# Experts' numbers held in TensorE's registers, and one wait at the top of its step

## Chip, cores and metric

The kernel runs on 1 core of one Trainium2 chip. The metric is the device time of one execution in microseconds (us). TensorE (PE) multiplies, VectorE (DVE), ScalarE (ACT) and GpSimd (POOL) do the elementwise work, SyncE (SP) issues loads. Every engine has an instruction stream of its own, and streams meet only in semaphores.

## What is computed

One decoder layer over 8 sequences of 256 tokens with 256 features: a retention block, a cross attention with 16 heads, and a mixture of 8 experts of which each token takes 2. The change lies in the last part:

```python
logits = jnp.einsum('btd,de->bte', x, gate_w)
probs = jax.nn.softmax(logits, axis=-1)
expert_weights, expert_indices = jax.lax.top_k(probs, TOP_K)       # TOP_K = 2
...
for i in range(E):                                                  # E = 8, D = 256, F = 1024
    wi = jnp.where(expert_indices == i, expert_weights, 0.0).sum(-1)
    h = jax.nn.silu(jnp.einsum('btd,df->btf', x, w1[i])) * jnp.einsum('btd,df->btf', x, w3[i])
    out = out + jnp.einsum('btf,fd->btd', h, w2[i]) * wi[..., None]
```

## The kernel before

The eight sequences go through attention and gating first, pipelined over three stages. Each token's row is scattered to the region of each of its two experts in a table of rows in memory. Then come the experts: the rows are cut into 39 slots (SLOTS) of 128 rows, each of one expert, and every slot is worked by TensorE in three pieces:

- `hidden_products` (L991), the ups: 96 f16 matmuls 128x128, made by `up` (L965, matmul L976). Each f32 value is split into a high and a low f16 half, so a product takes three matmuls. Two results, `u_ps` and `v2_ps`.
- `x_rows` (L954): two transposes (L958) that bring a slot's rows into the form which the ups need.
- `down` (L980): 24 f16 matmuls 128x256 (L987), result `y_ps`.

The step of slot sl (`expert_step`, L1009) runs ahead: it makes the ups of slot sl + 2 (LAG = 2), transposes the rows of slot sl + 4 (XLEAD = 4) and makes the downs of slot sl. 36 steps run in a loop that is unrolled three times (PE_UNROLL), the last three are written out.

The weights of two experts lie in `wsplit` side by side, and which half a slot uses follows from its expert's number. `expert_count` (L961) reads that number from a table that VectorE computed (`value_load`, L963); the sequencer then takes it modulo 2 and branches to one of two copies of the products. A step reads the table twice, once for sl + 2 and once for sl.

The other engines on a slot: for the ups, ScalarE takes silu of `u_ps` (L593), VectorE multiplies it with `v2_ps` into `h` (`hidden`, L1339), ScalarE rounds `h` to its high half (L600), VectorE subtracts for the low half (L1343, `hT_lo`). For the rows, ScalarE rounds the transposed rows (`round_x`, L585) and VectorE makes the low half (`rest_of_x`, L1330), which counts `xT_lo` up by one for each slot. Both engines work in a fixed order. VectorE's `expert_step` (L1364): the subtraction for a new expert's down weights if one begins (L1219), `hidden` of sl + 2, the two subtractions for a new expert's up weights if one begins there (L1219), the low half of `h`, the low half of the rows of sl + 4, and at last the scaling of the downs' result (L1380). ScalarE's order is the same in kind: weights, silu, weights, rounding of `h`, rounding of the rows.

TensorE's waits in a step of before, in order: `up_split`, `xT_lo` >= sl + 3, `h`, `su`, then the ups; `xT_lo` >= sl + 4, the loaded rows, then the transposes; the table, `down_split`, `hT_lo`, `yw`, then the downs.

Of the kernel before, what the change touches and what calls it, by code (L numbers as in the profile page):

```python
# [38 lines left out]
SLOTS = TOPK * N // P + NE - 1  # L39
UNROLL = 6  # L40
TURNS = 3
LAG = 2
XLEAD = 4
UP_PARTS = 2
PE_UNROLL = 3
# [51 lines left out]
def build(nc, x, ctx, pos, w_q, w_k, w_v, wq, wk, wv, wo, wo_b, gate_w, w1, w3, w2, out):  # L97
# [3 lines left out]
    with ExitStack() as stack:  # L101
# [139 lines left out]
        S = sems  # L241
# [419 lines left out]
        def _(pe):  # L661
# [292 lines left out]
            def x_rows(k, count):  # L954

                pe.wait_ge(loaded[k % XBUFS], count)
                for kb in range(KB):
                    last = nc.tensor.transpose(ring[3][:, kb * P:(kb + 1) * P], xrec[k % XBUFS][:, kb * P:(kb + 1) * P], ident[:])  # L958
                last.then_inc(S["xT_ps"], 1)

            def expert_count(sl):  # L961

                return pe.snap(pe.to_reg(pe.value_load(tab_count[0:1, bass.ds(sl, 1)], min_val=1, max_val=NE)))  # L963

            def up(k, mat, off, name):  # L965

                r = ring[(2 * k + mat) % TURNS]
                xs_hi, xs_lo = xT[k % TURNS][:, 0], xT[k % TURNS][:, 1]  # L970
                for f in range(FB):
                    for kb in range(KB):
                        at = mat * KB * F + kb * F + f * P
                        w_hi, w_lo = wsplit[:, off + at:off + at + P], wsplit[:, off + WSIZE + at:off + WSIZE + at + P]
                        for n, (w, rows_) in enumerate(((w_hi, xs_hi), (w_hi, xs_lo), (w_lo, xs_hi))):
                            last = nc.tensor.matmul(r[:, f * P:(f + 1) * P], w, rows_[:, kb, :],  # L976
                                                    start=(kb == 0 and n == 0), stop=(kb == KB - 1 and n == 2))
                last.then_inc(S[name], 1)

            def down(k, off):  # L980

                h_hi, h_lo = hT[k % TURNS][:, 0], hT[k % TURNS][:, 1]
                for f in range(FB):
                    at = 2 * KB * F + f * D
                    w_hi, w_lo = wsplit[:, off + at:off + at + D], wsplit[:, off + WSIZE + at:off + WSIZE + at + D]
                    for n, (rows_, w) in enumerate(((h_hi, w_hi), (h_hi, w_lo), (h_lo, w_hi))):
                        last = nc.tensor.matmul(ring[3][:, BANK:BANK + D], rows_[:, f, :], w,  # L987
                                                start=(f == 0 and n == 0), stop=(f == FB - 1 and n == 2))
                last.then_inc(S["y_ps"], 1)

            def hidden_products(sl, k, count):  # L991

                pe.wait_ge(S["up_split"], count * UP_PARTS)

                pe.wait_ge(S["xT_lo"], sl + 1)


                pe.wait_ge(S["h"], sl - 1)
                pe.wait_ge(S["su"], sl)

                buffer = pe.snap(pe.to_reg(count % 2))
                with pe.If_eq(pe.to_reg(buffer), 1):
                    up(k, 0, 0, "u_ps")
                    up(k, 1, 0, "v2_ps")
                with pe.If_ne(pe.to_reg(buffer), 1):
                    up(k, 0, 2 * WSIZE, "u_ps")
                    up(k, 1, 2 * WSIZE, "v2_ps")

            def expert_step(sl, k, loads):  # L1009

                if k < SLOTS - LAG:
                    hidden_products(sl + LAG, k + LAG, expert_count(sl + LAG))
                if k < SLOTS - XLEAD:

                    pe.wait_ge(S["xT_lo"], sl + XLEAD)
                    x_rows(k + XLEAD, loads)

                count = expert_count(sl)
                pe.wait_ge(S["down_split"], count)
                pe.wait_ge(S["hT_lo"], sl + 1)  # L1020

                pe.wait_ge(S["yw"], sl)
                buffer = pe.snap(pe.to_reg(count % 2))
                with pe.If_eq(pe.to_reg(buffer), 1):
                    down(k, 0)
                with pe.If_ne(pe.to_reg(buffer), 1):
                    down(k, 2 * WSIZE)
# [8 lines left out]
            pe.wait_ge(S["xT_lo"], 2)  # L1036
            x_rows(2, 16)
            pe.wait_ge(S["tab"], 1)
            hidden_products(1, 1, expert_count(1))
            pe.wait_ge(S["xT_lo"], 3)  # L1040
            x_rows(3, 2 * 16)
            with pe.Fori(0, LOOPED // PE_UNROLL) as it:
                for k in range(PE_UNROLL):
                    expert_step(it * PE_UNROLL + k, k, 16 * it + 16 * ((k + XLEAD) // XBUFS + 1))
            for sl in range(LOOPED, SLOTS):
                expert_step(sl, sl, 16 * ((sl + XLEAD) // XBUFS + 1))
# [379 lines left out]
```

## Time and profile before

| | |
|---|---|
| three runs | 741.01 us median (737.81 to 748.36) |
| the profiled execution | 737.28 us, of which the span is 735.7 us |
| granted TensorE clock, mean over the span | 0.944 of full speed |
| PE busy | 633.8 us (86%) |
| DVE busy | 433.7 us (59%) |
| ACT busy | 276.7 us (38%) |
| POOL busy | 213.5 us (29%) |

The span runs from the first to the last instruction. Busy times are sums over the whole span, in which the attention part fills about the first half and the experts the second. A matmul's end is modelled and matmuls overlap, so TensorE's holes are read from the order of time, not from its busy share.

### The profile page before, as it was taken

The numbers are of one execution on the slowest core, as the hardware profiler recorded it, in microseconds if no ns is written. First come the engines' busy times: TensorE is split into PE (matmuls) and PEld (weight loads), VectorE is DVE, ScalarE is ACT, GpSimd is POOL, SyncE is SP. The second block draws the span as 40 slices with busy tenths as digits, with TensorE's granted clock in tenths as the row PEclk, the third lists the DMA queues.
The fourth block names the chain that finished last, engine by engine and source line by source line (L and its number), as shares of the span: only waits on it lengthen the run. The fifth ranks groups of instructions, "written<-read, shape, count | busy, mean of one in ns | idle before, by whom it ended". The sixth has DMA issues, their size and how long they took to land.

```text
span 735.7 us, 20210 instructions
## 1 busy us (share of the span) xinstructions
PE 633.8 (86%) x7760; PEld 518.1 (70%) x7761; DVE 433.7 (59%) x817; ACT 276.7 (38%) x322; POOL 213.5 (29%) x267
## 2 busy tenths in 40 slices
PE   4779998989898989884178999999999999999993
PEld 3556766666666666542167888898888889889892
DVE  7255878678786878847535553735447354643331
ACT  2325453435344444630043433425343252522220
POOL 5102234343424252434211132222222223222222
PEclk9979999999999999966579999999999999999999
DMA  8300010101010000004414251434315243112110
GB/s 268 105 0 31 1 45 30 44 31 43 29 43 29 14 29 14 29 16 140 158 46 178 61 174 33 138 86 127 98 34 175 49 136 90 28 27 33 29 27 9
DMA packets 32197, 49.18 MB, mean 67 GB/s; under 512 B 4289, under 2 KB 25665, under 8 KB 32161
## 3 DMA queue, kind: packets, MB, share of 16 engines
q1 hardware_dynamic: 20192, 31.87, 12.5%
q0 software_dynamic: 9216, 14.19, 9.4%
q10 hardware_dynamic: 2752, 2.63, 1.0%
q8 instruction: 23, 0.38, 0.2%
q14 instruction: 14, 0.11, 0.0%
HBM read 36.93 MB, written 12.67 MB: 67 GB/s over the span
## 4 chain that ended last, share of the span: by engine, by line
PE 64%; DVE 15%; issue 7%; ACT 4%; POOL 4%; DMA 3%; SPq 1%; DVEq 1%; ACTq 0%; POOLq 0%
PE psum L976 25%; PE psum L987 14%; PE psum L714 5%; PE psum L804 5%; DVE m L1163 3%; POOL xs L414 3%; DVE wsplit L1219 2%; DVE rden L1170 2%; PE psum L782 2%; PE psum L787 2%; PE psum L700 2%; PE psum L751 1%; PE psum L705 1%; PE psum L845 1%; ACT wsplit L519 1%
## 5 line engine op out<-in xcount | busy, mean ns | idle before, releaser
L976 PE MATMUL psum<-v,wsplit 128*128 128x128 f16 x2496 | 145.5, 220 | 0.3 <-issue 0.3
L976 PEld LDWEIGHTS psum<-v,wsplit 128*128 128x128 f16 x2496 | 142.9, 99 | 1.8 <-issue 0.8
L1339 DVE TENSOR_TENSOR est<-psum,est 128x1024 f32<-128x1024 f32 x39 | 47.7, 1223 | 115.1 <-PE psum L976 114.9
L439 POOL DMA_INDIRECT out_dram<-x,meta x39 | 62.0, 1590 | 130.6 <-DVE x L1380 122.7
L987 PE MATMUL psum<-wsplit,KS 128*128 128x256 f16 x624 | 72.5, 273 | 11.3 <-issue 7.6
L593 ACT ACTIVATE est<-psum 128x1024 f32<-128x1024 f32 x39 | 39.9, 1024 | 105.2 <-PE psum L976 105.2
L976 PE MATMUL psum<-xn,wsplit 128*128 128x128 f16 x1248 | 73.7, 221 | 2.7 <-issue 1.6
L987 PEld LDWEIGHTS psum<-wsplit,KS 128*128 128x128 f16 x624 | 58.9, 98 | 23.8 <-issue 17.3
L976 PEld LDWEIGHTS psum<-xn,wsplit 128*128 128x128 f16 x1248 | 71.5, 99 | 5.5 <-issue 5.2
L1219 DVE SCALAR_TENSOR_TENSOR wsplit<-raw_w,wsplit 128x2048 f32 (+1 forms) x24 | 54.2, 2289 | 21.8 <-ACT wsplit L519 14.9
L433 POOL DMA_DIRECT2D xrec<-xs x41 | 23.7, 578 | 144.3 <-issue 137.4
L1163 DVE TENSOR_REDUCE m<-psum 128x4 bf16<-128x1024 f32 (+1 forms) x48 | 57.1, 1215 | 5.8 <-PE psum L770 5.7
L329 POOL TENSOR_SCALAR_AFFINE_SELECT wsplit<-wsplit 128x512 f32<-128x512 f32 (+1 forms) x48 | 40.6, 852 | 45.0 <-ACT wsplit L495 45.0
L495 ACT ACTIVATE wsplit<-psum 128x1024 f32<-128x1024 f32 x48 | 48.1, 1020 | 11.3 <-PE psum L787 10.1
L600 ACT ACTIVATE KS<-est 128x1024 f16<-128x1024 f32 x26 | 27.4, 1053 | 59.8 <-DVE est L1339 59.8
L519 ACT ACTIVATE wsplit<-raw_w 128x2048 f32 (+1 forms) x24 | 44.9, 1905 | 11.9 <-PE psum L987 9.1
L414 POOL DMA_INDIRECT xs<-rec_,dest_i x32 | 35.9, 1122 | 38.0 <-DVE dest_i L1212 30.7
L1343 DVE TENSOR_TENSOR KS<-est,KS 128x1024 f16<-128x1024 f32 x26 | 31.8, 1223 | 22.5 <-ACT KS L600 22.5
L368 POOL TENSOR_SCALAR ve<-ag 128x2 f32<-128x2 f32 x24 | 5.4, 224 | 128.0 <-DVE ag L1122 127.8
L987 PE MATMUL psum<-wsplit,QS 128*128 128x256 f16 x312 | 36.2, 273 | 5.5 <-issue 3.7
L804 PE MATMUL psum<-wsplit,vpad 128*32 128x128 f32 (+1 forms) x512 | 35.4, 340 | 4.3 <-ACT wsplit L495 4.1
L987 PEld LDWEIGHTS psum<-wsplit,QS 128*128 128x128 f16 x312 | 29.5, 98 | 11.8 <-issue 8.5
(213 smaller groups left out, 1003.9 us busy)
## 6 DMA issues: line engine op xcount, KB each, us to landing
raw_w<-in_L_ffn_w_dram SPq DMA_DIRECT2D x24, 1024.0 KB, 5.3
xrec<-xs POOLq DMA_DIRECT2D x42, 130.0 KB, 2.4
cin<-in_ctx_dram SPq DMA_DIRECT2D x8, 256.0 KB, 2.7
xin<-in_x_dram SPq DMA_DIRECT2D x8, 256.0 KB, 2.9
out_dram<-x ACTq DMA_DIRECT2D x8, 256.0 KB, 2.2
out_dram<-x,meta POOLq DMA_INDIRECT x39, 3.8
xs<-padrec ACTq DMA_DIRECT2D x4, 130.0 KB
xs<-padrec SPq DMA_DIRECT2D x4, 130.0 KB
```

The source lines that it names most:

```text
L329: return nc.gpsimd.affine_select(out=t, in_=t, pattern=pattern, compare_op=op, fill=fill, base=base_, channel_multiplier=cm)
L414: pool.indirect_dma_start(out=xs, out_offset=bass.IndirectOffsetOnAxis(ap=dest_i[:, col:col + 1], axis=0), in_=rec[c][:, j, :], in_offset= ...
L439: pool.indirect_dma_start(out=out_rows, out_offset=bass.IndirectOffsetOnAxis(ap=meta[k % UNROLL][:, 0:1].bitcast(U32), axis=0), in_=yw[k % ...
L495: nc.scalar.activation(dst, src, ACT.Exp, scale=SCALE).then_inc(exp_ready[u], 1)
L519: nc.scalar.activation(dst, raw_w[:, at], ACT.Copy, scale=WSCALE).then_inc(S["up_hi" if part < UP_PARTS else "down_hi"], 1)
L593: nc.scalar.activation(su[:], ring[2 * k % TURNS][:, :], ACT.Silu, scale=1.0 / WSCALE).then_inc(S["su"], 1)
L804: last = nc.tensor.matmul(r[o:o + QUAD, at + kb * P:at + T], value, exps[:, e0:e0 + T - kb * P], start=(i == 0 and kb == 0 and at == 0), s ...
L976: last = nc.tensor.matmul(r[:, f * P:(f + 1) * P], w, rows_[:, kb, :], start=(kb == 0 and n == 0), stop=(kb == KB - 1 and n == 2))
L987: last = nc.tensor.matmul(ring[3][:, BANK:BANK + D], rows_[:, f, :], w, start=(f == 0 and n == 0), stop=(f == FB - 1 and n == 2))
L1163: V.tensor_reduce(dst, place(f"s{u}", bt.par).rearrange("p (o i k) -> p o i k", o=2, k=nk), AX.X, ALU.max).then_inc(S["m"], 1)
L1219: V.scalar_tensor_tensor(lo, raw_w[:, at], WSCALE, hi, ALU.mult, ALU.subtract).then_inc(S["up_split" if part < UP_PARTS else "down_split"], 1)
L1339: V.tensor_tensor(h[:], ring[(2 * k + 1) % TURNS][:, :], su[:], ALU.mult).then_inc(S["h"], 1)
```

## The change

`expert_step` of TensorE now begins with a wait on `xT_lo`, the one that stood ahead of the transposes in the loop; the weaker one in `hidden_products` goes. Three registers hold the experts' numbers of three slots: the number of slot sl + 2 is read from the table at the ups and kept, and the downs of that slot, two steps later, take it from the register.

```diff
@@ hidden_products
                 pe.wait_ge(S["up_split"], count * UP_PARTS)
-                pe.wait_ge(S["xT_lo"], sl + 1)
                 pe.wait_ge(S["h"], sl - 1)
...
+            held = [pe.alloc_register(f"held{i}") for i in range(PE_UNROLL)]
+
+            def take_expert(sl, k):
+                count = expert_count(sl)
+                pe.reg_mov(held[k % PE_UNROLL], count)
+                return count
+
             def expert_step(sl, k, loads):
+                ahead = min(XLEAD, SLOTS - k) if isinstance(sl, int) else XLEAD
+                pe.wait_ge(S["xT_lo"], sl + ahead)
                 if k < SLOTS - LAG:
-                    hidden_products(sl + LAG, k + LAG, expert_count(sl + LAG))
+                    hidden_products(sl + LAG, k + LAG, take_expert(sl + LAG, k + LAG))
                 if k < SLOTS - XLEAD:
-                    pe.wait_ge(S["xT_lo"], sl + XLEAD)
                     x_rows(k + XLEAD, loads)
-                count = expert_count(sl)
+                count = pe.snap(held[k % PE_UNROLL])
                 pe.wait_ge(S["down_split"], count)
                 pe.wait_ge(S["hT_lo"], sl + 1)
...
             pe.wait_ge(S["tab"], 1)
-            hidden_products(1, 1, expert_count(1))
+            take_expert(0, 0)
+            hidden_products(1, 1, take_expert(1, 1))
```

## Rows read from the trace of the kernel before

**Rows 1.** The page, chain that ended last: shares of the span by line.

```profile
PE psum L976 25%; PE psum L987 14%; PE psum L714 5%; PE psum L804 5%; DVE m L1163 3%; POOL xs L414 3%; DVE wsplit L1219 2%; DVE rden L1170 2%; PE psum L782 2%; PE psum L787 2%; PE psum L700 2%; PE psum L751 1%; PE psum L705 1%; PE psum L845 1%; ACT wsplit L519 1%
```

**Rows 2.** Order of time, TensorE, a plain step (start, us, instructions, [idle before]).

```profile
525.15 5.53 PE L976 MATMUL psum<-xn,wsplit 128*128 128x128 f16 x96
530.52 0.39 PE L958 MATMUL psum<-ident,xrec 128*128 128x128 f32 x2
531.26 2.79 PE L987 MATMUL psum<-wsplit,KS 128*128 128x256 f16 x24 [0.35 <-issue]
533.88 5.52 PE L976 MATMUL psum<-v,wsplit 128*128 128x128 f16 x96
```

**Rows 3.** The same view: the ups of loop step 1 and of step 36.

```profile
401.08 5.52 PE L976 MATMUL psum<-v,wsplit 128*128 128x128 f16 x96
...
709.86 5.65 PE L976 MATMUL psum<-xn,wsplit 128*128 128x128 f16 x96
```

**Rows 4.** Waits of TensorE, 398 to 732: total us, times, longest.

```profile
PE psum L987 <- issue: 11.3, 27, 0.7
```

**Rows 5.** Line L963, TensorE's sequencer, whole span: ns min/median/max, first and last start.

```profile
L963 PEldq TENSOR_LOAD <-tab_count x77: 296/302/483, 380.1 to 720.9; - x77
```

**Rows 6.** Sequencer instructions of a step by line, and the ups after them.

```profile
L963 PEldq TENSOR_LOAD <-tab_count x1: 298/298/298, 512.4 to 512.4; - x1
...
L1022 PEldq EVENT_SEMAPHORE  x1: 51/51/51, 513.1 to 513.1; - x1
...
L963 PEldq FUSED_REGOPS  x2: 42/97/152, 514.5 to 515.0; - x2
...
516.16 5.52 PE L976 MATMUL psum<-v,wsplit 128*128 128x128 f16 x96
```

**Rows 7.** Order of time, VectorE and ScalarE, behind the ups of rows 2.

```profile
530.72 1.23 DVE L1339 TENSOR_TENSOR est<-psum,est 128x1024 f32<-128x1024 f32 x1 [4.53 <-PE psum L976]
...
531.98 1.06 ACT L600 ACTIVATE QS<-est 128x1024 f16<-128x1024 f32 x1 [2.92 <-DVE est L1339]
...
533.07 1.22 DVE L1343 TENSOR_TENSOR QS<-est,QS 128x1024 f16<-128x1024 f32 x1 [1.12 <-ACT QS L600]
...
534.28 0.42 DVE L1330 TENSOR_TENSOR v<-psum,v 128x256 f16<-128x256 f32 x1
```

**Rows 8.** Order of time, a step in which a new expert's up weights are split.

```profile
498.68 5.53 PE L976 MATMUL psum<-xn,wsplit 128*128 128x128 f16 x96 [0.25 <-issue]
...
507.16 5.52 PE L976 MATMUL psum<-v,wsplit 128*128 128x128 f16 x96
...
511.84 0.42 DVE L1330 TENSOR_TENSOR v<-psum,v 128x256 f16<-128x256 f32 x1
...
513.53 2.79 PE L987 MATMUL psum<-wsplit,KS 128*128 128x256 f16 x24 [0.63 <-issue]
```

**Rows 9.** Line L1219 from 398 on: ns min/median/max, first and last start.

```profile
L1219 DVE SCALAR_TENSOR_TENSOR wsplit<-raw_w,wsplit x18: 2283/2292/2320, 417.7 to 643.5; 128x2048 f32 x18
```

**Rows 10.** Order of time at the loop's entry: first ups, split of slot 3.

```profile
389.93 0.84 PE L976 MATMUL psum<-xn,wsplit 128*128 128x128 f16 x12 [1.15 <-DVE est L1339]
...
391.75 0.42 DVE L1330 TENSOR_TENSOR v<-psum,v 128x256 f16<-128x256 f32 x1
```

**Rows 11.** Idle stretches, TensorE's windows (us, busy, granted clock, DMA), ups begun low.

```profile
318.06 0.29 PE L813 MATMUL psum<-ident_b,m 128*128 128x128 bf16 x2 [2.93 <-DVE m L1163]
...
318.00:321.00 3.00, 2.58 (x20) 0.73 0.27 90
...
373.87 7.21 PE L976 MATMUL psum<-v,wsplit 128*128 128x128 f16 x96
...
391.00:394.00 3.00, 2.81 (x27) 0.51 0.24 95
...
718.00:721.00 3.00, 1.38 (x14) 1.00 0.16 47
...
720.23 2.79 PE L987 MATMUL psum<-wsplit,KS 128*128 128x256 f16 x24 [1.62 <-DVE x L1380]
```

## The prediction, made before the changed kernel ran

> **What bounds the kernel now.** I read the page's chain of work first: the two lines of the experts' products, L976 and L987, are its largest entries, 39% of the span [rows 1]. So I went to the experts' stage and laid TensorE's order of time beside VectorE's. A step there is 96 up products, 2 transposes, 24 down products, back to back but for short holes [rows 2]: ups 525.15 to 530.68, transposes to 530.91, downs 531.26 to 534.05, next ups from 533.88 (a new matmul enters before the last one drains). From the ups at 401.08 (loop step 1) to those at 709.86 (step 36) there are 35 steps in 308.78 us [rows 3], 8.82 us each. TensorE's own work sets that: 5.53 + 0.23 + 2.79 = 8.55, and the holes make the rest. The holes that nothing but issue explains sum to 11.3 us ahead of the downs [rows 4]. The reader is to see that they are what the change can win, and that they are small.
>
> **What is removed.** Each step reads the table twice; the trace has 77 reads of 302 ns median [rows 5], 39 of them ahead of downs. With its register work one read holds the sequencer from 512.4 to 513.1, where the next wait is handled, some 0.8 us [rows 6]. Of the two reads of a step the one after the transposes goes. A step's holes of 0.2 to 0.7 us can close: at most 11.3 us, if the downs still set the pace. The read ahead of the ups stays; before, it ran beside the downs: its first register instruction came at 514.5, and the ups followed at 516.16 with no hole [rows 6].
>
> **What is moved.** The wait on xT_lo >= sl + 4 stood between ups and transposes; it now stands ahead of the table read and the ups. Its condition is that slot sl + 3 is split in both halves, and that slot was transposed only at the end of the step before. So ask when the split is ready. In a plain step [rows 7]: the ups end at 530.68, VectorE takes the product 530.72 to 531.95, ScalarE rounds 531.98 to 533.04, VectorE subtracts 533.07 to 534.29, and only then splits the rows, 534.28 to 534.70. That is 4.02 us after the ups' end, and 0.82 us after the moment when the next ups now start. In the old place the wait had over 4 us more to spare. In a step in which a new expert's up weights are split, two more weight subtractions stand in VectorE's order ahead of it: ups end 504.21, the rows' split ends 512.26, 8.05 us later; the next ups had started at 507.16 [rows 8]. After the loop's first turns there are 18 weight subtractions, 3 for each of 6 experts [rows 9], so 6 such steps.
>
> The new wait therefore closes a ring: ups, VectorE, ScalarE, VectorE, wait, ups. Queued behind it on TensorE are the table read, the ups, the transposes of slot sl + 4 and the downs; behind the ups waits VectorE with this very chain. Nothing runs ahead any more.
>
> **What comes after the release.** The table read is behind the wait, so it can't hide beside the downs. No row shows this pair, so I bound it. From below by the split step: the rows were ready at 512.26, the read followed at 512.4, the downs' first matmul at 513.53 [rows 6, 8]: 1.27 us, with one short branch and fewer waits than the ups have. From above by the ups' own path, 514.5 to 516.16: 1.66 us [rows 6], which may include waiting for the array. I take 1.45, between the two. The register copy adds a 0.03 us kind of instruction to it; the old wait before the transposes and the weaker one in hidden_products are passed by then, at nothing. The removed second read is worth nothing either: the downs end at about the ups' end + 3.05, ahead of the ring's 4.02, so a closed hole only lengthens the idle time.
>
> A rule of the Trainium skill ("Perfetto Trace Analysis", section Sequencer Loop) says that engine instructions are pushed into a queue and wait for their semaphores there, while control instructions run on the sequencer itself. By it, a wait carried by a matmul wouldn't hold up a later table read; the rival "the read runs ahead" below is that case. The trace speaks against it here, since the next instruction behind the new wait is the table read, and at 512.4 one started only after the release at 512.26 [rows 6, 8].
>
> **The sum.** Plain step: 5.53 + 4.02 + 1.45 = 11.0 us. Split step: 5.53 + 8.05 + 1.45 = 15.03. From step 1 to step 36 there are 34 steps behind a real wait (the last one waits for a slot split a step earlier and may win 0.3: 8.5). 28 x 11.0 + 6 x 15.03 + 8.5 = 406.7, less 308.8: **+98**. At the loop's entry the first ups started at 389.93, while slot 3 was split until 392.17 [rows 10]; with 1.45 they start at 393.6, run mostly at the low clock (7.2 us, as at 373.87 [rows 11]), and the ring's 5.47 brings step 1's ups to 406.3 instead of 401.08: **+5**. The tail of two steps has no ups and stays: 0.
>
> **The clock.** TensorE is now idle in each step: in a plain one for 4.02 + 1.45 - 3.05 = 2.4 us, in a split one for 6.4. What rows show: after an idle stretch of 2.93 us at 318.06 [rows 11] the granted clock of 318 to 321 was 0.73 on the mean, so it fell to the lower of its two levels (1.2 of 2.4 GHz); an idle 1.62 us ahead of 720.23 left 718 to 721 at 1.00. At the loop's entry, 391 to 394, it was 0.51. The price of one fall: ups begun at the low level at 373.87 took 7.21 us against 5.53 [rows 2, 11], 1.7 us, and in the ring they are on the path in full. Split steps, far above 2.93: 6 x 1.7 = **+10**. Plain steps: bounds 0 and 28 falls, 0 and 48 us. 2.4 lies between 1.62 and 2.93, nearer to the upper row, so I take about two in three, 18 falls: **+31**.
>
> Total: 98 + 5 + 10 + 31 = 144. Against the profiled execution's own 737.3 (span 735.7) that is **881 us**. The median of the runs, 741.0, lies 3.7 above; the range takes that in.
>
> **Rivals.**
> - *The clock holds in plain steps.* Same ring, only the six split steps fall: 737.3 + 98 + 5 + 10 = 850. For it: 1.62 us left the clock high. Against it: the 2.93 row, and that each step repeats the gap.
> - *The read runs ahead of the release.* Then the ups start right at it: 28 x 9.55 + 6 x 13.58 + 8.5 - 308.8 = +49, entry +4, clock +10: 800. The ring remains, as 4.02 is beyond the downs' end.
> - *Not slower.* If the rows' split were ready before the downs end, the wait would cost nothing and the closed holes would give up to 11.3 us: 726. This decides where the split comes less than 3.05 - 1.45 = 1.6 us after the ups' end, so that the read still hides; the rows show 4.02 and 8.05. VectorE's order would have to put the rows' split ahead of the subtraction, and the change doesn't touch VectorE. The same holds where the compiler kept 77 reads: the holes stay, the wait too.
>
> **How the numbers follow.** The forecast (ring, with clock falls in many plain steps) 0.55; clock holds 0.26; read runs ahead 0.12; not slower 0.04; above 906 0.03. The range 838 to 906 holds the first two: its lower end is the held clock with the release at 1.27 (34 x 0.18 = 6 less) and a little more, its upper one all 28 falls and 1.66 (850 + 48 + 7 = 905). The likeliest case alone: 862 to 905. Faster by over 2% 0.01, within 2% (about what a measurement of this kernel can tell from no change) 0.03, slower 0.96.
>
> **What the changed kernel's profile would show.** Table reads on L963: 39 instead of 77. Ahead of every ups in the loop an idle time of TensorE of about 2.4 us, released by VectorE's split L1330, and six of about 6.4. VectorE's split ending 4.0 us after the ups' end as before, and the ups starting 1.3 to 1.7 us after it. The granted clock at 0.50 in stretches of the experts' stage that were 1.00 throughout. Steps of 11 to 12.7 us. Downs following the transposes without a hole. I am wrong if ups start before the rows' split ends, or if the time stays under 800; wrong in the clock term alone if the stage's clock stays at 1.00 and the time comes to about 850.

## The result, and the profile after

The changed kernel takes **877.73 us** (median of 4, 872.99 to 885.34) against 739.41 us before: ratio 1.186, 95% interval [1.182, 1.191]. The profiled execution has 879.02 us with a span of 877.4, 141.7 us more than the span before. Lines have moved by up to 9: VectorE's product is now L1348 (before L1339), the low half of h L1352 (L1343), the split of the rows L1339 (L1330), the scaling L1389 (L1380).

From the page of the changed kernel: busy time, its 40 slices with the granted clock, and the chain by line.

```profile
PE 669.7 (76%) x7760; PEld 556.5 (63%) x7761; DVE 434.3 (49%) x817; ACT 276.8 (32%) x322; POOL 214.0 (24%) x267
...
PEclk9989999999999976588899799799799898899999
...
PE psum L976 27%; DVE est L1348 5%; PE psum L714 4%; PE psum L804 4%; DVE m L1172 3%; ACT KS L600 2%; POOL xs L414 2%; DVEq L1356 2%; DVE rden L1179 2%; ACT QS L600 1%; ACT wsplit L519 1%; PE psum L782 1%; PE psum L787 1%; PE psum L700 1%; PE psum L705 1%
```

In the chain of before [rows 1] the downs, L987, held 14%; now they are not among the lines shown, and VectorE's product, ScalarE's rounding and VectorE's sequencer stand there instead. The slices of the experts' stage, 9 throughout before, drop to 8 and 7 again and again.

Order of time of the changed kernel, TensorE, a plain step, the step in which new weights are split, and the ups behind it:

```profile
537.06 5.53 PE L976 MATMUL psum<-v,wsplit 128*128 128x128 f16 x96 [2.49 <-issue]
542.42 0.39 PE L958 MATMUL psum<-ident,xrec 128*128 128x128 f32 x2
542.65 2.78 PE L987 MATMUL psum<-wsplit,QS 128*128 128x256 f16 x24
548.30 7.16 PE L976 MATMUL psum<-xn,wsplit 128*128 128x128 f16 x96 [2.86 <-issue]
555.29 0.39 PE L958 MATMUL psum<-ident,xrec 128*128 128x128 f32 x2
555.51 2.78 PE L987 MATMUL psum<-wsplit,KS 128*128 128x256 f16 x24
565.05 7.95 PE L976 MATMUL psum<-v,wsplit 128*128 128x128 f16 x96 [6.76 <-issue]
```

and VectorE in the same stretch:

```profile
535.32 0.42 DVE L1339 TENSOR_TENSOR xn<-psum,xn 128x256 f16<-128x256 f32 x1
...
542.63 1.22 DVE L1348 TENSOR_TENSOR est<-psum,est 128x1024 f32<-128x1024 f32 x1 [6.50 <-PE psum L976]
...
546.18 0.42 DVE L1339 TENSOR_TENSOR v<-psum,v 128x256 f16<-128x256 f32 x1
...
557.47 4.49 DVE L1228 SCALAR_TENSOR_TENSOR wsplit<-raw_w,wsplit 128x2048 f32 x2 [0.67 <-ACT wsplit L519]
...
563.08 0.42 DVE L1339 TENSOR_TENSOR v<-psum,v 128x256 f16<-128x256 f32 x1
```

This is the ring. The plain step's ups end at 542.59, the rows' split at 546.60, 4.01 us later as before [rows 7], and the next ups start at 548.30. Downs follow the transposes without the hole of [rows 2], but they end at 545.43 and TensorE then stands still for 2.86 us. In the split step the ups end at 555.46, the rows' split at 563.50, 8.04 us later [rows 8], and the idle time is 6.76 us. The ups at 548.30 and 565.05 take 7.16 and 7.95 us instead of 5.53. TensorE's windows (us, busy, granted clock, DMA share, GB/s) show why:

```profile
548.00:549.00 1.00, 0.70 (x13) 1.00 0.00 0
550.00:553.00 3.00, 3.00 (x31) 0.50 0.34 41
565.00:570.00 5.00, 4.95 (x47) 0.50 0.54 147
```

The granted clock is at its lower level, 0.50 of full speed, when the ups of the split step begin. In those of 548.30 it drops to that level only after they have begun, behind 2.86 us of idle time. Below, such a drop is called a fall of the clock. TensorE's waits, 398 to 860 (total, times, longest), and the table reads of the whole span:

```profile
PE psum L976 <- issue: 117.4, 35, 6.8
```

```profile
L963 PEldq TENSOR_LOAD <-tab_count x39: 296/303/494, 381.2 to 850.1; - x39
```

The 11.3 us of holes ahead of downs [rows 4] are gone, and so are 38 of the 77 reads [rows 5]; 117.4 us of idle time ahead of ups came instead. All of it is labelled issue, since the table read behind the release is what ends it; with the read ahead of the wait, in e3 below, the label is VectorE's split. The loop's ends:

```profile
394.61 7.84 PE L976 MATMUL psum<-xn,wsplit 128*128 128x128 f16 x96 [4.79 <-issue]
...
407.86 5.53 PE L976 MATMUL psum<-v,wsplit 128*128 128x128 f16 x96 [2.56 <-issue]
...
851.77 5.52 PE L976 MATMUL psum<-xn,wsplit 128*128 128x128 f16 x96
```

From step 1 to step 36 it is 443.91 us instead of 308.78 [rows 3], 135.1 more. Step 1 starts 6.8 us later than before, and the tail is 0.2 shorter: together the 141.7 us.

### The profile page after: what moved, and what is told of

Same layout as the page of the kernel before. It is cut to its first block, busy times and chain, and to the rows that moved or that the text cites. A ratio compares the mean times of both kernels' runs of the same rounds, so it can differ in the third digit from the quotient of the medians.

```text
span 877.4 us, 20023 instructions
## 1 busy us (share of the span) xinstructions
PE 669.7 (76%) x7760; PEld 556.5 (63%) x7761; DVE 434.3 (49%) x817; ACT 276.8 (32%) x322; POOL 214.0 (24%) x267
## 4 chain that ended last, share of the span: by engine, by line
PE 47%; DVE 19%; issue 15%; ACT 8%; POOL 4%; DVEq 3%; DMA 2%; ACTq 1%; SPq 0%; POOLq 0%
PE psum L976 27%; DVE est L1348 5%; PE psum L714 4%; PE psum L804 4%; DVE m L1172 3%; ACT KS L600 2%; POOL xs L414 2%; DVEq L1356 2%; DVE rden L1179 2%; ACT QS L600 1%; ACT wsplit L519 1%; PE psum L782 1%; PE psum L787 1%; PE psum L700 1%; PE psum L705 1%
## 5 line engine op out<-in xcount | busy, mean ns | idle before, releaser
L976 PE MATMUL psum<-v,wsplit 128*128 128x128 f16 x2496 | 165.4, 235 | 76.3 <-issue 76.3
L976 PEld LDWEIGHTS psum<-v,wsplit 128*128 128x128 f16 x2496 | 161.2, 107 | 83.1 <-issue 83.1
L1348 DVE TENSOR_TENSOR est<-psum,est 128x1024 f32<-128x1024 f32 x39 | 47.7, 1224 | 260.3 <-PE psum L976 260.3
L976 PE MATMUL psum<-xn,wsplit 128*128 128x128 f16 x1248 | 90.9, 248 | 46.8 <-issue 46.8
L976 PEld LDWEIGHTS psum<-xn,wsplit 128*128 128x128 f16 x1248 | 88.9, 114 | 50.0 <-issue 50.0
L987 PE MATMUL psum<-wsplit,KS 128*128 128x256 f16 x624 | 72.4, 273 | 2.1 <-DVE x L1389 2.1
L987 PEld LDWEIGHTS psum<-wsplit,KS 128*128 128x128 f16 x624 | 60.9, 98 | 9.1 <-issue 2.3
L1228 DVE SCALAR_TENSOR_TENSOR wsplit<-raw_w,wsplit 128x2048 f32 (+1 forms) x24 | 54.2, 2288 | 17.4 <-ACT wsplit L519 11.2
L495 ACT ACTIVATE wsplit<-psum 128x1024 f32<-128x1024 f32 x48 | 48.1, 1021 | 11.3 <-PE psum L787 10.3
L1352 DVE TENSOR_TENSOR KS<-est,KS 128x1024 f16<-128x1024 f32 x26 | 31.8, 1223 | 22.5 <-ACT KS L600 22.5
L987 PE MATMUL psum<-wsplit,QS 128*128 128x256 f16 x312 | 36.2, 273 | 1.3 <-DVE x L1389 1.3
L804 PE MATMUL psum<-wsplit,onepad 128*32 128x128 f32 (+1 forms) x512 | 34.5, 330 | 0.0
```

What stands on the lines that cost most here:

```text
L495: nc.scalar.activation(dst, src, ACT.Exp, scale=SCALE).then_inc(exp_ready[u], 1)
L804: last = nc.tensor.matmul(r[o:o + QUAD, at + kb * P:at + T], value, exps[:, e0:e0 + T - kb * P], start=(i == 0 and kb == 0 and at == 0), s ...
L1228: V.scalar_tensor_tensor(lo, raw_w[:, at], WSCALE, hi, ALU.mult, ALU.subtract).then_inc(S["up_split" if part < UP_PARTS else "down_split"], 1)
L1348: V.tensor_tensor(h[:], ring[(2 * k + 1) % TURNS][:, :], su[:], ALU.mult).then_inc(S["h"], 1)
```

## Experiments: registers or wait

**e1, the registers alone.** The change without its two moved waits:

```diff
-                ahead = min(XLEAD, SLOTS - k) if isinstance(sl, int) else XLEAD
-                pe.wait_ge(S["xT_lo"], sl + ahead)
...
                 if k < SLOTS - XLEAD:
+                    pe.wait_ge(S["xT_lo"], sl + XLEAD)
                     x_rows(k + XLEAD, loads)
...  # hidden_products
+                pe.wait_ge(S["xT_lo"], sl + 1)
```

> The registers alone: numbers held as in the changed kernel, all waits at their old places. Theory (the moved wait is the whole loss; the dropped table read only closes holes ahead of the downs, 11.3 us in all): 726 to 738 us, ups still starting before the rows' split ends, granted clock 1.00 in the experts' stage. Rival (copying and holding the numbers costs time of its own on TensorE's sequencer): over 760 us.

Measured: 732.74 us, ratio to before 0.991 [0.988, 0.994]. TensorE's waits of this kernel, 398 to 728:

```profile
PE psum L958 <- DMA xrec<-xs: 5.3, 4, 1.9
PE psum L987 <- issue: 3.5, 9, 0.5
```

The holes ahead of the downs fell from 11.3 us to 3.5. Of the 7.8 us won, 5.3 turned up as a new wait: the transposes now reach GpSimd's loads of rows too early four times. The registers gain a little, 0.9%, and cost nothing; this version beats both kernels. To load the rows earlier as well wasn't tried.

**e2, the wait alone.** The kernel before with the wait at the top and both table reads:

```diff
+                ahead = min(XLEAD, SLOTS - k) if isinstance(sl, int) else XLEAD
+                pe.wait_ge(S["xT_lo"], sl + ahead)
                 if k < SLOTS - LAG:
                     hidden_products(sl + LAG, k + LAG, expert_count(sl + LAG))
                 if k < SLOTS - XLEAD:
-                    pe.wait_ge(S["xT_lo"], sl + XLEAD)
                     x_rows(k + XLEAD, loads)
...  # hidden_products
-                pe.wait_ge(S["xT_lo"], sl + 1)
```

> The wait at the top alone: the table is read twice a step as before. Theory (the ring of ups, VectorE's split and wait sets the pace, and the second read lies beside it): 870 to 890 us, like the changed kernel, with 77 table reads and a hole ahead of the downs that costs nothing. Rival (a part of the loss comes from the registers): 860 us or less.

Measured: 875.60 us, ratio 1.188 [1.181, 1.195]: the changed kernel's whole loss. TensorE's waits, 398 to 860:

```profile
PE psum L976 <- issue: 104.2, 35, 6.7
PE psum L987 <- issue: 7.5, 23, 0.6
```

7.5 us of holes ahead of the downs are back and lengthen nothing; they only take from the idle time ahead of the ups. The second read is worth nothing inside the ring.

## Experiments: what the ring is made of

**e3, the read ahead of the wait.** On the changed kernel:

```diff
+                count_ahead = take_expert(sl + LAG, k + LAG) if k < SLOTS - LAG else None
                 ahead = min(XLEAD, SLOTS - k) if isinstance(sl, int) else XLEAD
                 pe.wait_ge(S["xT_lo"], sl + ahead)
                 if k < SLOTS - LAG:
-                    hidden_products(sl + LAG, k + LAG, take_expert(sl + LAG, k + LAG))
+                    hidden_products(sl + LAG, k + LAG, count_ahead)
```

> The changed kernel with the table read of the step ahead of the wait instead of behind it. Theory (0.8 us of the read lie between release and ups in each of 34 steps, and with the idle time of a plain step down from 2.3 to 2.9 us to 1.5 to 2.1 us most of its clock falls go): 27 us from the read and 10 to 21 us from the clock, 830 to 842 us. If the clock falls as often as before: 850 us. Rival (the read is not on the path): 877 us.

Measured: 830.35 us, ratio 1.125 [1.120, 1.130]. Two plain steps of TensorE, and VectorE's split of the rows ahead of the second:

```profile
507.68 5.53 PE L976 MATMUL psum<-v,wsplit 128*128 128x128 f16 x96 [1.70 <-DVE v L1340]
...
517.75 5.53 PE L976 MATMUL psum<-v,wsplit 128*128 128x128 f16 x96 [1.70 <-DVE xn L1340]
```

```profile
516.81 0.42 DVE L1340 TENSOR_TENSOR xn<-psum,xn 128x256 f16<-128x256 f32 x1
```

The ups follow the split's end, 517.23, by 0.52 us; on the same path, the shorter branch, the changed kernel needs 1.33 (535.74 to 537.06), and 1.70 on the longer one (546.60 to 548.30). Over the 34 steps it is 0.52 to 1.00 us, 0.72 on the mean, instead of 1.28 to 1.78, 1.49 on the mean. The idle time of plain steps is 1.69 to 2.17 us, and the ups behind all of them take 5.53 us: no clock fall is left in the loop but the six behind split steps. One line's place is worth 47 us: 34 x 0.77 = 26 of the read itself, the rest of the clock.

**e4 and e9, work in the idle time.** The changed kernel with small products of a constant ahead of the wait. e4 has 34 of 128 columns, e9 has 8 of 512; the diff is e4's. The wait on `h` ahead of them is one that the ups need as well.

```diff
+                if not isinstance(sl, int):
+                    pe.wait_ge(S["h"], sl + 1)
+                    for n in range(FILL):
+                        nc.tensor.matmul(ring[2 * (k + LAG) % TURNS][:, 0:P], ident_h[:], ident_h[:], start=True, stop=True)
                 ahead = min(XLEAD, SLOTS - k) if isinstance(sl, int) else XLEAD
                 pe.wait_ge(S["xT_lo"], sl + ahead)
```

> The changed kernel with 34 small f16 products (128x128, of the identity, overwritten afterwards and not used) ahead of the wait in each loop step, about 1.9 us of TensorE work in the idle time. Theory (the clock falls because TensorE idles, and each fall costs 1.6 us of ups on the path): some 13 falls of plain steps go, 850 to 860 us; split steps still idle over 4 us and may still fall. Rival (the clock term is not on the path, or the falls have another cause): 874 us or more.

Measured for e4: 931.96 us, ratio 1.262 [1.256, 1.267], a miss on every theory. The instruction queue of its page and a step of its TensorE point to the reason:

```profile
q8 instruction: 123, 2.02, 0.9%
```

```profile
606.60 1.78 PE L1023 MATMUL psum<-ident_h 128*128 128x128 f16 x15 [3.45 <-issue]
610.11 2.21 PE L1023 MATMUL psum<-ident_h 128*128 128x128 f16 x19 [1.72 <-issue]
612.11 0.96 PE L977 MATMUL psum<-xn,wsplit 128*128 128x128 f16 x8
615.91 4.26 PE L977 MATMUL psum<-xn,wsplit 128*128 128x128 f16 x44 [2.85 <-issue]
```

The kernel before and the changed one fetch 23 packets of instructions, 0.38 MB; e4 fetches 123, 2.02 MB. Its groups are torn in the middle by stretches in which TensorE waits for nothing that the profile shows. That the fetches make these stretches is inferred: where no more is fetched, in e9, they are missing but for one in the loop's first turn. e4 says nothing on the clock, so e9 does the same work with fewer instructions:

> The filler again with a sixth of the instructions: 8 products of 512 columns of the identity ahead of the wait, about 1.8 us of TensorE work in the idle time, overwritten and not used. Theory of the clock: with at most 1 us of idle time left in a plain step its clock falls go, split steps still fall, 852 to 862 us. Rival (falls come whatever fills the gap, or aren't on the path): 874 us or more. Theory of the first filler's loss (the loop's code no longer stays in the engine's instruction memory): the instruction queue's packets are back at 23.

Measured for e9: 858.85 us, ratio 1.160 [1.153, 1.167]. Its queue and a step:

```profile
q8 instruction: 23, 0.38, 0.2%
```

```profile
516.70 1.89 PE L1023 MATMUL psum<-ident_h 128*128 128x512 f16 x8
519.41 5.52 PE L977 MATMUL psum<-v,wsplit 128*128 128x128 f16 x96 [0.82 <-issue]
```

With 0.7 to 1.2 us of idle time (1.4 in the loop's first turn, where one group of ups is also torn for 1.2) the ups behind all plain steps run at the full clock; the six behind split steps, which still idle about 5 us, don't. The ring's length is unchanged, so the 19 us that e9 wins (877.73 to 858.85) are about the price of the plain steps' falls. In the changed kernel 14 of 28 plain steps have ups of 7.15 or 7.16 us; 14 x 1.62 = 22.7.

## Experiments: where the awaited split stands

**e5, the rows first.** The changed kernel with the rows moved up in both engines' order:

```diff
                     silu(sl + LAG, k + LAG)
+                if k < SLOTS - XLEAD:
+                    round_x(sl + XLEAD, k + XLEAD)
+                if k < SLOTS - LAG:
                     first = successor_of(sl + LAG)
...
                     round_hidden(sl + LAG, k + LAG)
-                if k < SLOTS - XLEAD:
-                    round_x(sl + XLEAD, k + XLEAD)
...  # VectorE: rest_of_x in the same way, from behind rest_of_hidden to behind hidden
```

> The changed kernel with the rows' split moved up in ScalarE's and VectorE's order: ScalarE rounds the rows right behind the silu, VectorE subtracts them right behind the product, both ahead of weights and of the rounding of h. Theory (the loss is that the awaited split is last in VectorE's order): the split ends some 1.7 us after the ups' end in plain and split steps alike, the release and the read of 1.5 us end near the downs' end, clock 1.00 in the experts' stage, 728 to 745 us. Rival (a wait ahead of the ups costs by itself, wherever the split stands): over 830 us.

**e6**, the same move on the kernel before, **e7**, on e1, and **e8**, on e3:

> The kernel before with the same move of the rows' split, as the control. Theory (the split is not waited for there): 735 to 742 us, no difference from before. Rival (the order itself gains or costs): outside 728 to 752 us.

> Registers alone, waits at their old places, and the rows' split moved up. Theory: as the registers alone, 724 to 738 us. If the split steps' transposes, which waited for the split in the kernel before, gain as well, up to 2 us less.

> The changed kernel with the rows' split moved up and the table read ahead of the wait. Theory (nothing of the ring is left ahead of the downs' end): 724 to 738 us, ups following the downs without a hole. Rival (the wait still shows): 745 us or more.

The column says where TensorE's wait on `xT_lo` stands, and for the wait at the top whether the table is read behind it or ahead of it:

| | waits | median us | ratio to before |
|---|---|---|---|
| e5 | top, read behind | 754.75 | 1.021 [1.016, 1.025] |
| e6 | old places | 753.99 | 1.021 [1.017, 1.026] |
| e7 | old places, registers | 748.71 | 1.013 [1.009, 1.018] |
| e8 | top, read ahead | 752.30 | 1.017 [1.011, 1.023] |

All four levels were missed, and the control e6 says by what: its rival came true, the order alone costs about 15 us. e8's rival (745 us or more) is met in number for the same reason. Between themselves the four tell what was asked. With the split early, the wait at the top costs 754.75 - 748.71 = 6 us over the registers alone, and with the read ahead of it 4, which the spread of the runs nearly hides, instead of the changed kernel's 145 over e1. The control's cost, in a split step of e6 (ScalarE, VectorE, TensorE):

```profile
554.52 0.38 ACT L585 ACTIVATE v<-psum 128x256 f16<-128x256 f32 x1 [1.88 <-PE psum L959]
...
555.80 3.71 ACT L519 ACTIVATE wsplit<-raw_w 128x2048 f32 x2 [0.89 <-issue]
...
558.50 4.49 DVE L1220 SCALAR_TENSOR_TENSOR wsplit<-raw_w,wsplit 128x2048 f32 x2 [2.58 <-ACT wsplit L519]
...
564.05 0.48 DVE L1382 TENSOR_SCALAR x<-psum,meta 128x256 f32<-128x256 f32 x1
...
565.23 2.79 PE L988 MATMUL psum<-wsplit,KS 128*128 128x256 f16 x24 [1.83 <-DVE x L1382]
```

ScalarE's rounding of the rows now waits for the transposes, and the weights wait behind it. VectorE waits 2.58 us for them, its scaling of the last downs ends after the transposes, and the next downs wait 1.83 us for it. Such waits are 14.2 us in 8 over the stage, where the kernel before has 3.0 in 2 (the longer one in [rows 11]): 11.2 of the 15 us. Another 3.6 us are waits of the transposes for loaded rows, of which the kernel before has none.

**e10, behind the weights.** So the rows moved up by one place only, ahead of the rounding and the low half of h:

```diff
+                if k < SLOTS - XLEAD:
+                    round_x(sl + XLEAD, k + XLEAD)
+                if k < SLOTS - LAG:
                     round_hidden(sl + LAG, k + LAG)
-                if k < SLOTS - XLEAD:
-                    round_x(sl + XLEAD, k + XLEAD)
...  # VectorE: rest_of_x ahead of rest_of_hidden in the same way
```

> The changed kernel with the rows' split moved up by one place only: ahead of the rounding and subtraction of h, still behind a new expert's weights. Theory (what the wait costs is where the split stands): in plain steps the split ends some 1.8 us after the ups' end and nothing is lost; in the six split steps it still stands behind 4.5 us of weights, ends 6.5 to 6.9 us after the ups' end and costs about 5 us and a clock fall each: 765 to 790 us, and without the late weights of the former order. Rival (some other part of the top wait costs): over 800 us.

Measured: 780.49 us, ratio 1.055 [1.049, 1.060]. TensorE and VectorE of e10:

```profile
514.87 5.53 PE L977 MATMUL psum<-xn,wsplit 128*128 128x128 f16 x96 [0.52 <-issue]
...
528.91 8.13 PE L977 MATMUL psum<-v,wsplit 128*128 128x128 f16 x96 [5.67 <-issue]
```

```profile
526.89 0.41 DVE L1340 TENSOR_TENSOR v<-psum,v 128x256 f16<-128x256 f32 x1
```

In plain steps 0.6 us of idle time or less is left. In the split step the ups end at 520.40 and the rows' split at 527.30, 6.90 us later, behind the weights: 5.67 us of idle time, and a clock fall. What the wait costs follows the place of the split. What this order costs by itself, in the kernel before, wasn't measured.

## Why the prediction was right, and where its terms were off

881 us were forecast and 877.73 measured, inside the likeliest case's 862 to 905. Step by step:

- **The ring: right.** The rows' split ends 4.01 and 8.04 us after the ups' end (forecast 4.02 and 8.05). Release to ups was put at 1.45 between 1.27 and 1.66; measured 1.28 to 1.78, 1.49 on the mean, with the upper end a little over the bound. Step 1 to 36 grew by 135.1 us; without the clock's 22.7 and 13.4 (below) that leaves +99.0, against +98.
- **The read behind the wait: right.** Taking it out of the ring is e3's 47 us, of which the clock's part is about 20 by e9; the rest is 34 steps by 0.8.
- **The second read is worth nothing in the ring: right** by e2, and e1 bounds what it could give, 7 us (739.70 to 732.74) of the 11.3.
- **The clock in plain steps: mechanism right, size off.** "About two in three, 18 falls: +31" was 14 falls, 22.7 us by the ups' lengths and 19 by e9. A fall costs 1.62 us (forecast 1.7), and it comes only after the ups have begun. Plain steps idled 2.46 to 2.94 us (forecast 2.4), and half of them had a fall, but not by length: behind 2.46 us one group of ups met a fall and one didn't, and so it was behind 2.82. Placing 2.4 between 1.62 and 2.93 could not give the count, and which steps have a fall stays open.
- **The clock in split steps: size off the other way.** 6 x 1.7 = 10 was forecast; the ups behind them took 7.66, 7.83, 7.95, 7.97, 7.22 and 7.96, together 13.4 us over 5.53 each. The price of one fall at 373.87 [rows 11] was too low for these. The two errors cancel to 5 us of 41, and the ring and the entry took back 3 of these: that the total is closer than its terms is luck.
- **The loop's entry: +5 forecast, +6.8 measured**; slot 3's split came at 393.21 instead of 392.17 [rows 10], 1 us of it from ahead of the loop.

In the changed kernel's trace the register instruction that carries the wait starts at 535.8, right behind the split's end at 535.74, and the table read behind it at 535.9. With this the trace agrees with the rule of the Trainium skill that was weighed ("Perfetto Trace Analysis", section Sequencer Loop): the wait and the read are control instructions here, and these run on the sequencer itself. The rival that the read ran ahead falls by these times and by e3, the clock rival by the 14 long ups, the third by the ring.

## What to carry to other kernels

Before a wait is moved up, look when its condition becomes true, not whether it held in the old place: a wait that in most turns was met over 4 us ahead can close a ring when it stands one group of ups, 5.5 us, earlier. Then list what stands behind it in the stream; a register load that was free beside matmuls is paid in every turn once it follows the wait. Two edits that arrive as one (here +0.9% gained by the registers and 18.8% lost by the wait) are worth running apart.

## What was not expected of the hardware

- e4 added 204 instructions to the loop's body (34 products with a weight load each, three steps) and lost 54 us more; the instruction queue moved 2.02 MB instead of 0.38, 100 packets more, some 16 KB each, over the 12 turns. 48 added instructions (e9) moved none. That the limit lies between these two bodies is all that the runs show. The Trainium skill ("Advanced Engine Details and Errata", section ISA Cache) gives TensorE 128 KB in lines of 16 KB, 256 instructions each; the packets' size agrees with the lines. By an estimate from that page's figure, e4's body (three steps with two copies of ups and downs, a weight load to each product, and the 204: some 1,700 instructions) takes about 106 of the 128 KB, so its size alone does not explain why it was fetched again.
- A little more idle time in each step brought the falls of the clock. No plain step of e3, idle for 1.69 to 2.17 us, had a fall; of those of the changed kernel, idle for 2.46 to 2.94 us, 14 of 28 had one; the long idle times of split steps (4.7 us and more, in the changed kernel, e2, e3, e9 and e10) always led to one. The stretch just ahead of the ups is not all that counts: e2 has 13 falls in plain steps, the shortest of them behind 2.05 us, less than e3's longest. The downs of that step had waited too, 0.26 us:

```profile
517.96 2.79 PE L987 MATMUL psum<-wsplit,KS 128*128 128x256 f16 x24 [0.26 <-issue]
522.79 7.15 PE L976 MATMUL psum<-v,wsplit 128*128 128x128 f16 x96 [2.05 <-issue]
```

Summed over a step, e2's falls begin at 2.28 us, and among 2.3 to 2.9 us steps with and without a fall lie side by side, in e2 and in the changed kernel.
